# Merging the first two stages of a two-layer graph network kernel on one core

## The chip, the cores and the metric

The kernel is one program on one core of a Trainium2 chip. The metric is device time in microseconds (us) of one execution. Five engines work side by side and are ordered by semaphores alone: PE (TensorE, matrix products and transposes), DVE (VectorE), ACT (ScalarE), POOL (GpSimd, which here mostly issues indirect DMAs) and SP (SyncE, which issues DMAs). ACT and SP issue DMAs through hardware queues, POOL through a software queue.

## The reference

There are 12500 nodes with 128 features and 200000 edges, sorted by `dst`. Two graph layers follow each other, each with a residual and a layer norm. What this case touches is the beginning of the first layer:

```
h   = relu(x @ W_ft + b_ft)              # per node
pos = h[:, :3]
transformed = h[src] @ W_conv + b_conv   # computed per node, gathered per edge
dpos = pos[src] - pos[dst]; dist = norm(dpos, axis=1)
...
msgs = transformed * aberr               # 4 views
agg  = segment_sum(msgs, dst)            # per view, then batch norm, W1, layer norm, W2
x    = layernorm(x + layer0(x)); x = layernorm(x + layer1(x))
```

So each node needs one row of 132 numbers in a table (`node_table`: 128 of `h @ W_conv + b_conv`, 3 of `pos`, one of padding), and each edge needs its `src` and `dst` by partition.

## The kernel before, in words

**Stage one** (lines 314 to 571). The nodes are worked off in 25 quads of four tiles of 128 rows. For a quad SP loads `x_in`; PE transposes its four tiles into the bank `pt` (L451); ACT copies `pt` to `xT` (L516); PE multiplies by `W_ft` into `ph` (L461); ACT makes `hT` from it with bias and relu (L519); PE multiplies `hT` by `w_conv`, which also carries the positions along (L470); DVE copies the positions into `pos_grid` (L551) and writes `row_out` with the bias added (L554); POOL stores `row_out` into `node_table` (L430). All these buffers are double, and PE runs a quad ahead: transposes of quad c, rows of quad c-1, product of quad c. The loop is a hardware loop over pairs of quads, with its first 8 and last quads written out.

The three edge lists come in by ACT's queue at the very start, as rows (`by_row`, 104 partitions, three stretches of 640). They are needed with the edges across the partitions, so behind the last quad DVE casts two of them to f32 (L563), PE turns them in nine rounds of five transposes (L491), and ACT (four fifths, L525) and DVE (one fifth, L566) copy the result to `src_i`, `dst_i` and `ew`. An edge tile is a column of 128 edges; five tiles are a unit, two units a span, and there are 157 spans.

**Stage two** (lines 573 to 696), behind a barrier. DVE finds the first node of each unit and span (`first`, `first2`, `offset`, `steps`), splits `src` into its low and high byte (`src_lo`, `src_hi`), computes every edge's distance from its unit's first node (`slot`), and checks by reductions that the data fit the fast path. PE spreads the first nodes over all partitions, POOL makes small index constants and at the end takes the maximum over the partitions (L607). The result is `sorted_flag`, on which the branch to the fast path hangs.

**Stage three** (from line 700), behind another barrier, is the first edge pass. POOL gathers rows of `node_table` for 6 or 7 of a span's 10 tiles (L900) and scatters sorted records (L913). SP loads two small windows of positions per span (L847) and stores the gathered rows (L854). PE, ACT and DVE work out distances and ranks. Before its first span SP writes zeros over `sorted_table` in 12 DMAs, POOL makes constants (L875 to L887), and DVE clears buffers and prepares `bucket` (high byte of `src`) and `pair` (a number made of `dst` and the low byte of `src`, and a copy of `ew`). POOL may gather span q+2 when DVE has measured span q and the store of span q has landed. The later stages are not touched by the change.

## Time and profile before

| what | us |
|---|---|
| median of 3 runs (4179.52 to 4185.9) | 4181.44 |
| the profiled execution's own time | 4184.93 |
| its span in the trace | 4183.3 |
| PE busy | 3333.1 (80%) |
| DVE busy | 3200.5 (77%) |
| ACT busy | 2819.8 (67%) |
| POOL busy | 2790.1 (67%) |

The span is from the first to the last instruction. A busy share is an average over stages that differ, so it does not tell what holds a given stage. The stages touched here fill the first 160 us or so of the span; the first edge pass goes on to about 1590 us. The idle time of an engine that nobody waits for costs nothing. "Issue" in a row is time in which the engine waited for nothing that the profile shows.

### The profile page before, as it was taken

How to read it: one execution, taken by the hardware profiler on the slowest of the kernel's cores; microseconds unless marked ns; L12 is line 12 of the kernel's file. 1: busy time of each engine (PE TensorE's matmuls, PEld its weight loads, DVE VectorE, ACT ScalarE, POOL GpSimd, SP SyncE). 2: the span in 40 equal slices, each digit the busy share in tenths (PEclk: the TensorE clock that was granted, in tenths of full speed). 3: DMA queues.
4: the chain of work that ended last, by engine and by line, in shares of the span. 5: the costliest groups of instructions: out<-in, count | busy, mean ns of one | idle time of the engine just before them, and what ended most of it. 6: DMA issues, size and time to landing. Idle time of an engine off the chain costs nothing. (4 is left out here: it accounts for less than half of the span.)

```text
span 4183.3 us, 115292 instructions
## 1 busy us (share of the span) xinstructions
PE 3333.1 (80%) x30222; PEld 3071.3 (73%) x30222; DVE 3200.5 (77%) x10216; ACT 2819.8 (67%) x6760; POOL 2790.1 (67%) x2930
## 2 busy tenths in 40 slices
PE   6478777777777771788888817885999999999998
PEld 4367666666666660688888806775999999999998
DVE  2788888888888888888888885665777777777776
ACT  3477777777777772576666603443778787878786
POOL 3477777777777771677777700675777777777775
PEclk9699989999888885899999958997999999999999
DMA  5344444444444441677778783675333333333332
GB/s 159 90 115 122 119 119 120 122 117 122 114 115 114 118 114 21 166 199 193 197 194 200 192 264 121 217 227 160 69 77 74 73 74 73 74 76 75 74 74 55
DMA packets 592007, 522.82 MB, mean 125 GB/s; under 512 B 329973, under 2 KB 485697, under 8 KB 591911
## 3 DMA queue, kind: packets, MB, share of 16 engines
q1 hardware_dynamic: 454310, 291.51, 24.9%
q0 software_dynamic: 94192, 195.52, 20.5%
q10 hardware_dynamic: 43409, 34.66, 2.6%
q8 instruction: 41, 0.67, 0.1%
q14 instruction: 55, 0.45, 0.0%
HBM read 343.60 MB, written 177.79 MB: 125 GB/s over the span
## 5 line engine op out<-in xcount | busy, mean ns | idle before, releaser
L900 POOL DMA_INDIRECT w_src_row<-node_table,w_at_src x1021 | 968.6, 949 | 324.9 <-issue 285.2
L2543 POOL DMA_INDIRECT edge_room<-h_table,g_at_dst x980 | 935.0, 954 | 313.7 <-issue 265.0
L1676 PE MATMUL w_pw<-w_weighed,w_row_in 128*128 128x224 f32 x3140 | 632.9, 360 | 200.6 <-ACT w_weighed L1643 109.7
L1676 PEld LDWEIGHTS w_pw<-w_weighed,w_row_in 128*128 128x128 f32 x3140 | 593.6, 193 | 239.8 <-issue 123.8
L1689 POOL DMA_INDIRECT w_row_in<-node_table,w_at_late x549 | 558.7, 1018 | 215.2 <-issue 149.3
L2674 PE MATMUL g_ps<-edge_room,g_same 128*128 128x129 f32 x3920 | 481.9, 278 | 0.0
L1643 ACT ACTIVATE w_weighed<-w_put,aberr_room 128x56 f32<-128x56 f32 x1570 | 398.4, 329 | 108.1 <-DVE w_put L1607 106.9
L2674 PEld LDWEIGHTS g_ps<-edge_room,g_same 128*128 128x128 f32 x3920 | 454.7, 192 | 0.0
L2774 DVE TENSOR_TENSOR g_pick<-g_sp,g_node_f 128x1024 bf16<-128x1024 f32 x196 | 239.5, 1222 | 259.0 <-PE g_sp L2638 230.8
L2762 DVE TENSOR_SCALAR g_same<-g_iota_f,g_lo,g_record 128x256 f32<-128x256 f32 x1176 | 412.7, 418 | 8.4 <-DVE g_lo L2752 7.9
L2686 PE MATMUL g_ps<-edge_room,g_win_same 128*128 128x129 f32 x3136 | 394.6, 279 | 10.3 <-ACT edge_room L2595 10.3
L1614 DVE TENSOR_TENSOR w_weighed<-w_put,aberr_room 128x280 f32<-128x280 f32 x942 | 368.1, 446 | 41.3
L2686 PEld LDWEIGHTS g_ps<-edge_room,g_win_same 128*128 128x128 f32 x3136 | 367.3, 192 | 10.5 <-issue 10.5
L2107 POOL DMA_INDIRECT early_room<-h_low,pre_at x196 | 186.4, 951 | 280.2 <-DMA h_low<-h 220.8
L956 ACT ACTIVATE w_apart<-w_pr,w_neg_p 56x512 bf16<-56x512 f32 (+1 forms) x471 | 287.8, 611 | 119.7 <-PE w_pr L1034 92.2
L2560 ACT ACTIVATE src_lo<-g_iota_f,g_neg_lo 128x256 bf16<-128x256 f32 x784 | 334.1, 500 | 12.7 <-DVE g_in_win L2735 12.7
L2569 ACT ACTIVATE g_win_same<-src_hi,g_win_record 128x256 f32<-128x256 bf16 x784 | 334.2, 496 | 11.9 <-ACT src_hi L2564 4.5
L2652 PE MATMUL g_pw<-g_held_part,g_pick 128*128 128x128 bf16 x4704 | 297.1, 220 | 36.8 <-DVE g_pick L2774 27.0
L960 ACT ACTIVATE w_pick<-w_apart,w_one_c 56x512 bf16<-56x512 bf16 (+1 forms) x471 | 306.2, 650 | 15.3
L1100 PE MATMUL w_pg<-w_grid_parts,w_pick_lo 128*128 128x147 bf16 x3294 | 316.4, 267 | 0.0
L2652 PEld LDWEIGHTS g_pw<-g_held_part,g_pick 128*128 128x128 bf16 x4704 | 277.4, 98 | 47.9 <-DVE g_pick L2774 35.9
L1087 PE MATMUL w_pd<-w_win_parts,w_pick 56*128 56x9 bf16 x1570 | 63.8, 165 | 297.8 <-ACT w_pick L960 297.8
(325 smaller groups left out, 6749.5 us busy)
## 6 DMA issues: line engine op xcount, KB each, us to landing
gathered<-w_src_row SPq DMA_DIRECT2D x79, 462.0 KB
w_row_in<-gathered SPq DMA_DIRECT2D x79, 462.0 KB
aggT<-w_total SPq DMA_DIRECT2D x157, 224.0 KB
gathered<-w_src_row SPq DMA_DIRECT2D x78, 396.0 KB
w_row_in<-gathered SPq DMA_DIRECT2D x78, 396.0 KB
aggT<-w_zeros ACTq DMA_DIRECT2D x157, 159.5 KB
a_in<-aggT SPq DMA_DIRECT2D x50, 500.0 KB
a_again<-aggT SPq DMA_DIRECT2D x24, 1024.0 KB
```

The lines of the kernel that those rows point to most:

```text
L900: pool.indirect_dma_start(src_row[q.h][:, k, :], None, node_table, bass.IndirectOffsetOnAxis(ap=at_src[q.h][:, k:k + 1], axis=0),).then_in ...
L1614: last = nc.vector.tensor_tensor(weighed[b % 4][:, :, v, :], put[b % 4][:, :, :], aberr[:, v, here].unsqueeze(2).to_broadcast([P, TPU, WIN ...
L1643: last = nc.scalar.activation(weighed[b % 4][:, k, v, :], put[b % 4][:, k, :], ACT.Copy, scale=aberr[:, v, bass.ds(u * TPU + k, 1)])
L1676: last = nc.tensor.matmul(pw[b % 4][:, :, :], row_in[s][:, b % 2 * TPU + k, 0:F], weighed[b % 4][:, k, :, :], start=(k == 0), stop=(k == T ...
L1689: pool.indirect_dma_start(row_in[s][:, 2 * TPU - LATES[s % 2] + a, :], None, node_table, bass.IndirectOffsetOnAxis(ap=at_late[s][:, a:a + ...
L2543: pool.indirect_dma_start(h_row[r][:, j, 0:F], None, h1_table, bass.IndirectOffsetOnAxis(ap=at_dst[r][:, j:j + 1], axis=0),).then_inc(rows ...
L2560: last = nc.scalar.activation(apart[:, j, :], iota_f[:, :], ACT.Abs, bias=neg_lo[q.h][:, r * PW + j:r * PW + j + 1])
L2569: last = nc.scalar.activation(win_same[e][:, j, :], equal[:, j, :], ACT.Copy, scale=win_record[q.h][:, r * PW + j, 1:2])
L2652: last = nc.tensor.matmul(pw[e][:, j, :], pick[e][:, j, i, :], held_part[k][:, r * PW + j, i, :], start=(i == 0 and k == 0), stop=(i == BL ...
L2674: last = nc.tensor.matmul(ps[q.h][t][:, :], same[r][:, j, t * P:(t + 1) * P], rows_of(q, r, j), start=(r == 0 and j == 0), stop=False, ski ...
L2686: last = nc.tensor.matmul(ps[q.h][t][:, :], win_same[e][:, j, t * P:(t + 1) * P], win_row[e][:, j, :], start=False, stop=(r == PARTS - 1 a ...
L2762: last = nc.vector.tensor_scalar(same[r][:, j, :], iota_f[:, :], lo[r][:, j:j + 1], record[r][:, j, 1:2], ALU.is_equal, ALU.mult)
```

## The change

The first two stages become one block.

- **Loads of x.** SP issues the first load of `x` ahead of `w_conv`. `x_in` and `row_out` are four buffers deep instead of two; `xT`, `hT`, `pt` and `ph` become single. ACT issues the edge lists only when the first `x` has landed, `dst` first, and the tails of the lists behind the third quad. POOL issues the weights of later stages when the lists are in.
- **Stores of rows** go from POOL's queue to SP's, in one row with the loads. All loops of the stage are written out.
- **Turning.** The lists are turned in twelve rounds, one behind each of the quads 10 to 21: four transposes for each of three stretches and then three for the last tile of all three. All results are copied by ACT, from a bank of their own.
- **Slots and checks.** What stage two did on DVE is cut into ten pieces, behind the quads 14 to 23. The copies to `src_lo` and `src_hi` go to ACT. The maximum over the partitions is taken by a transpose on PE and a reduction on DVE, so no all-reduce of POOL is left there.
- **Stage three.** `src_hi` takes the place of `bucket`, `src_lo` replaces the subtraction in `pair`, and the copy of `ew` goes. SP loads the windows of the first span ahead of the zeros, and those of each further span one span earlier.

```diff
-            x_in = [tensor(ctx, f"x_in{h}", [P, 4, F]) for h in range(2)]
-            xT = [tensor(ctx, f"xT{h}", [P, 4 * P]) for h in range(2)]
-            pt = [bank(ctx, f"pt{h}", [P, 4 * P]) for h in range(2)]
+            DEEP = 4
+            x_in = [tensor(ctx, f"x_in{i}", [P, 4, F]) for i in range(DEEP)]
+            xT = tensor(ctx, "xT", [P, 4 * P])
+            row_out = [tensor(ctx, f"row_out{i}", [P, 4, ROW]) for i in range(DEEP)]
+            pt = bank(ctx, "pt", [P, 4 * P])
+            turn_room = bank(ctx, "turn_room", [P, 4 * P])
...
+            ROUNDS = 3 * (ET + 1)
+            FIRST_ROUND = 10
 @block.sync
-                sp.wait_ge(conv_cleared, 1)
-                sp.dma_start(w_conv[:, 0:F], W_conv).then_inc(weights_in, 16)
                 def load(q):
-                    after(sp, x_transposed, q.c - 1)
+                    after(sp, x_transposed, q.c - DEEP + 1)
...
+                def store(q):
+                    sp.wait_ge(row_ready, q.c + 1)
+                    for t, k, n in stretches(q):
+                        sp.dma_start(quad_rows(node_table, q, t, k, n),
+                                     row_out[room(q)][0:n, t:t + k, :]).then_inc(row_stored[room(q)], 16)
+                def body(q):
+                    load(q.back(2 - DEEP))
+                    store(q.back(1))
+                load(Quad(0, 0))
+                sp.wait_ge(conv_cleared, 1)
+                sp.dma_start(w_conv[:, 0:F], W_conv).then_inc(weights_in, 16)
+                for c in range(1, DEEP - 2):
+                    load(Quad(c, c % 2))
+                each_quad(body)
 @block.tensor
+                def turn_edges(r):
+                    j, t = r // (ET + 1), r % (ET + 1)
+                    if j < 2:
+                        pe.wait_ge(rows_cast, j + 1)
+                    else:
+                        pe.wait_ge(edges_in[2], 16)
+                    after(pe, turn_taken, r)
...
                 def body(q):
                     transpose_x(q)
                     sum_rows(q.back(1))
                     sum_h(q)
+                    turn_edges(q.c - FIRST_ROUND)
+                    if q.c == FIRST_ROUND + ET + 4:
+                        spread_firsts()
...
+                pe.wait_ge(worst_ready, 1)
+                pe.wait_ge(turn_taken, ROUNDS)
+                nc.tensor.transpose(turn_room[0:1, 0:P], worst[:, 0:1], ident[:, :]).then_inc(worst_turned, 1)
 @block.scalar
+                act.wait_ge(pads_cleared, 3)
+                act.wait_ge(x_loaded[0], 16)
                 for j, (held, given, _) in enumerate(lists):
                     act.dma_start(by_row[j][:, :, :],
...
+                def body(q):
+                    tile(q)
+                    take_turned(q.c - FIRST_ROUND)
+                    if q.c == 2:
+                        load_tails()
+                    if q.c == NQ - 1:
+                        cast_half(0)
+                        cast_half(1)
 @block.vector
+                def body(q):
+                    add_bias(q)
+                    if q.c == 1:
+                        small_constants()
+                    if q.c == FIRST_ROUND - 2:
+                        cast_rows(0)
+                    if q.c == FIRST_ROUND - 1:
+                        cast_rows(1)
+                    if q.c == dst_at:
+                        find_firsts()
...
+                    if q.c == dst_at + 8:
+                        spread_of_windows()
+                        find_half(0, BUCKET - 1)
+                    if q.c == dst_at + 9:
+                        find_half(1, 2 ** 15 - BUCKET)
+                        worst_of_all()
-                nc.gpsimd.partition_all_reduce(worst_all[:, :], worst[:, :], P,
-                                               bass.bass_isa.ReduceOp.max).then_inc(worst_shared, 1)
 stage three, SP
+                    load(Span(fixed, 0))
                     sp.wait_ge(zeros_ready, 1)
...
                     def body(q):
-                        load(q)
+                        load(q.back(-1))
                         store(q.back(1))
 stage three, DVE
-                    chain.link(nc.vector.tensor_scalar(bucket_i[:, :], src_i[:, :], 2 ** 15 - BUCKET, None,
-                                                       ALU.bitwise_and))
-                    chain.link(nc.vector.tensor_copy(bucket[:, :], bucket_i[:, :]))
                     chain.link(nc.vector.scalar_tensor_tensor(
-                        out=pair[:, 0, :], in0=dst_i[:, :], scalar=float(BUCKET), in1=src_i[:, :],
+                        out=pair[:, :], in0=dst_i[:, :], scalar=float(BUCKET), in1=src_lo[:, :],
                         op0=ALU.mult, op1=ALU.add))
-                    chain.link(nc.vector.tensor_tensor(pair[:, 0, :], pair[:, 0, :], bucket[:, :],
-                                                       ALU.subtract))
-                    chain.link(nc.vector.tensor_copy(pair[:, 1, :], ew[:, :]))
```

The next rows are PE's instructions in program order. Before, at the end of stage one: behind the last quad (its last rows are two small ones, L470) come the rounds that turn the lists.

```order
L451 MATMUL pt<-ident,x_in 128x84
L470 MATMUL pr<-w_conv,hT 128x132 x4
L461 MATMUL ph<-xT,w_ft 128x212
L470 MATMUL pr<-w_conv,hT 128x132
L470 MATMUL pr<-w_conv,hT 84x132
L491 MATMUL pt<-ident,by_row_f 128x104 x4
L491 MATMUL ph<-ident,by_row_f 128x104
L491 MATMUL pt<-ident,by_row_f 128x104 x4
L491 MATMUL ph<-ident,by_row_f 128x104
```

Now, from quad 9 on: a round (L525) stands behind the product of each quad from the tenth on.

```order
L490 MATMUL pt<-ident,x_in 128x128 x4
L509 MATMUL pr<-w_conv,hT 128x132 x4
L500 MATMUL ph<-xT,w_ft 128x512
L490 MATMUL pt<-ident,x_in 128x128 x4
L509 MATMUL pr<-w_conv,hT 128x132 x4
L500 MATMUL ph<-xT,w_ft 128x512
L525 MATMUL turn_room<-ident,by_row_f 128x104 x4
L490 MATMUL pt<-ident,x_in 128x128 x4
L509 MATMUL pr<-w_conv,hT 128x132 x4
```

The rounds moved from behind the last quad to between the quads, and write a bank of their own.

The next rows are POOL's. Before, from the last store of stage one to the first gather of stage three: an `ISA` row stands ahead of the all-reduce (L607) and another ahead of the first index constant of stage three (L875).

```order
L430 DMA node_table<-row_out 84x132
L314 UNCONDITIONAL_BRANCH
L180 ISA
L600 UNCONDITIONAL_BRANCH
L602 IOTA count_i 128x1
L604 IOTA count_i 128x56
L607 ISA
L607 ISA worst_all<-worst 128x1
L571 UNCONDITIONAL_BRANCH
L180 ISA
L298 TENSOR_LOAD sorted_flag
...
L873 UNCONDITIONAL_BRANCH
L875 ISA
L875 IOTA w_tile_start_i 128x147
```

Now, from the last small weight to the same constant (L964):

```order
L475 DMA ln_b<-in_L_gnn_ln_bias 128x1 x2
L314 UNCONDITIONAL_BRANCH
L180 ISA
L298 TENSOR_LOAD sorted_flag
L1394 COMPARE_AND_BRANCH
L962 UNCONDITIONAL_BRANCH
L964 IOTA w_tile_start_i 128x147
```

The stores of the rows, the all-reduce and both `ISA` rows beside it are gone from POOL; the index constants of the old stage two stand near its start.

## Rows read from the trace of the kernel before

**Rows 1.** Windows by stage: us, busy (x) of five engines, PEclk, DMA share, GB/s
```profile
0.00:20.24 20.24, 0.00 (x0) 0.03 (x1) 0.24 (x5) 0.02 (x1) 4.65 (x18) 1.00 0.84 192
96.20:107.90 11.70, 9.08 (x45) 7.39 (x45) 5.34 (x12) 7.58 (x9) 2.07 (x2) 0.54 0.11 34
107.90:129.80 21.90, 1.84 (x4) 0.92 (x4) 18.22 (x47) 0.56 (x1) 0.92 (x3) 0.50 0.00 0
129.80:153.10 23.30, 0.00 (x0) 0.00 (x0) 16.11 (x41) 0.69 (x5) 11.48 (x14) 0.50 0.42 136
```

**Rows 2.** Groups by line, POOL, 140 to 1592 us: busy, mean ns | idle before
```profile
L900 POOL DMA_INDIRECT w_src_row<-node_table,w_at_src x1021 | 968.6, 949 | 324.9 <-issue 285.2 <-DVE edge_room L1242 25.4 <-DVE w_at_cell L1282 6.4
L913 POOL DMA_INDIRECT sorted_table<-w_rec_sb,w_at_cell x109 | 103.0, 945 | 54.1 <-issue 47.6 <-DMA sorted_table<-w_rec_sb,w_at_cell 5.2 <-DVE w_at_cell L1282 1.2
```

**Rows 3.** DMA queues, 5 to 20 us: packets, MB, share of 16 engines
```profile
q10 hardware_dynamic: 1017, 1.92, 57.1%
...
q1 hardware_dynamic: 1170, 0.52, 18.8%
```

**Rows 4.** DMA issues, 0 to 260 us: count, KB each, median us to landing
```profile
node_table<-row_out POOLq DMA_DIRECT2D x24, 264.0 KB, 3.5
...
b_ft_c<-in_L_gnn_b_ft SPq DMA_DIRECT2D x1, 0.5 KB, 6.9
```

**Rows 5.** Timeline of the first quads: start, duration, instruction, [idle before]
```profile
20.24 1.09 PE L451 MATMUL pt<-ident,x_in 128*128 128x128 f32 x4 [20.24 <-DMA x_in<-in_x]
...
26.20 2.13 PE L470 MATMUL pr<-w_conv,hT 128*128 128x132 f32 x8
```

**Rows 6.** Timeline of one late quad, PE and ACT
```profile
87.92 1.02 PE L461 MATMUL ph<-xT,w_ft 128*128 128x512 f32 x2
...
88.98 0.69 ACT L519 ACTIVATE hT<-ph,b_ft_c 128x512 f32<-128x512 f32 x1 [1.64 <-PE ph L461]
89.56 0.58 ACT L516 COPY xT<-pt 128x512 f32<-128x512 f32 x1
...
90.72 1.02 PE L461 MATMUL ph<-xT,w_ft 128*128 128x512 f32 x2
```

**Rows 7.** Timeline of the last quad and of the turning
```profile
91.16 0.14 PEld L451 LDWEIGHTS pt<-ident,x_in 128*128 128x128 f32 x1 [0.24 <-issue]
...
95.98 0.28 DVE L554 TENSOR_TENSOR row_out<-pr,bias_conv_all 84x132 f32<-84x132 f32 x1
...
100.53 0.92 PE L491 MATMUL pt<-ident,by_row_f 104*128 104x104 f32 x4
...
105.25 1.81 ACT L525 COPY ew<-pt 128x416 f32<-128x416 f32 x2 [0.50 <-PE ph L491]
```

**Rows 8.** Timeline of stage two, DVE's slots
```profile
116.91 1.78 DVE L649 TENSOR_TENSOR edge_room<-dst_i,pb_base 128x1570 f32<-128x1570 int32 x1
```

**Rows 9.** Timeline of the beginning of stage three
```profile
131.31 0.20 ACT L934 COPY w_at_src<-src_i 128x7 int32<-128x7 int32 x1 [22.85 <-PEq L181]
...
138.64 0.27 POOL L875 IOTA w_tile_start_i<- 128x147 int32 x1 [9.03 <-issue]
...
140.20 0.23 DVE L1146 CAST w_before_b<-w_before_f 128x128 bf16<-128x128 f32 x1 [3.23 <-POOL w_before_f L887]
...
146.19 1.80 DVE L1167 TENSOR_TENSOR w_pair<-w_pair,w_bucket 128x1570 f32<-128x1570 f32 x1
...
149.03 0.98 DVE L1170 COPY w_pair<-ew 128x1570 f32<-128x1570 f32 x1
...
166.72 0.94 POOL L900 DMA_INDIRECT w_src_row<-node_table,w_at_src  x1 [7.15 <-DVE edge_room L1242]
```

**Rows 10.** Timeline in the middle of stage three: the 96th span's split and store
```profile
1004.71 1.81 SPq L847 DMA_DIRECT2D w_pos_win<-node_table  x2
...
1005.10 0.16 DVE L1183 TENSOR_TENSOR w_win_parts<-w_win_rest,w_win_parts 56x6 bf16<-56x6 f32 x1
...
1013.33 0.38 SPq L854 DMA_DIRECT2D gathered<-w_src_row  x1
```

More of the change, by code:

```diff
@@ L419, in _ @@
                        for b in range(ZB)])
-                def store(q):
-                    if isinstance(q.c, int) and q.c < LEAD:
-                        some = -(-len(later) // LEAD)
-                        for to, of in later[some * q.c:some * (q.c + 1)]:
-                            pool.dma_start(to, of).then_inc(later_in, 16)
-                    if missing(q):
-                        return
-                    gate(pool, row_ready, q.c + 1, pool_passed)
-                    for t, k, n in stretches(q):
-                        pool.dma_start(quad_rows(node_table, q, t, k, n),
-                                       row_out[q.h][0:n, t:t + k, :]).then_inc(row_stored[q.h], 16)
-                quads(pool, store)
-                for q in (Quad(NQ - 2, (NQ - 2) % 2), Quad(NQ - 1, (NQ - 1) % 2)):
-                    pool.wait_ge(row_stored[q.h], landed(q))
+                for j in range(3):
+                    pool.wait_ge(edges_in[j], 16)
+                for to, of in later:
+                    pool.dma_start(to, of).then_inc(later_in, 16)
                 pool.wait_ge(later_in, 16 * len(later))
@@ L447, in transpose_x @@
                         return
-                    pe.wait_ge(x_loaded[q.h], landed(q))
-                    after(pe, xT_ready, q.c - 1)
+                    pe.wait_ge(x_loaded[room(q)], came(q))
+                    after(pe, xT_ready, q.c)
                     for t, n in enumerate(sizes(q)):
-                        last = nc.tensor.transpose(pt[q.h][:, t * P:t * P + n], x_in[q.h][0:n, t, :],
+                        last = nc.tensor.transpose(pt[:, t * P:t * P + n], x_in[room(q)][0:n, t, :],
                                                    ident[0:n, 0:n])
@@ L470, in sum_rows, with spread_firsts @@
                         last = nc.tensor.matmul(pr[q.h][t // 2][0:n, t % 2, :],
-                                                hT[q.h][:, t * P:t * P + n], w_conv[:, :],
+                                                hT[:, t * P:t * P + n], w_conv[:, :],
                                                 start=True, stop=True)
                     last.then_inc(row_summed, 1)
+                def turn_edges(r):
+                    if not 0 <= r < ROUNDS:
+                        return
+                    j, t = r // (ET + 1), r % (ET + 1)
[4 more added lines that the diff above has]
+                    after(pe, turn_taken, r)
+                    pieces = [(t, k) for k in range(TPU - 1)] if t < ET else [(m, TPU - 1) for m in range(ET)]
+                    for at, (m, k) in enumerate(pieces):
+                        last = nc.tensor.transpose(
+                            turn_room[:, at * P:at * P + EU],
+                            by_row_f[j][:, m, :].rearrange("u (p k) -> u k p", k=TPU)[:, k, :],
+                            ident[0:EU, 0:EU])
+                    last.then_inc(edges_turned, 1)
+                def spread_firsts():
+                    pe.wait_ge(first_ready, 1)
+                    nc.tensor.matmul(pb_win, ones[:, :], win_first_f[:, :], start=True, stop=True)
+                    nc.tensor.matmul(pb, ones[:, :], first[:, :], start=True, stop=True)\
+                        .then_inc(first_spread, 1)
                 def body(q):
@@ L520, in tile, with take_turned @@
+                    nc.scalar.activation(hT[:, 0:m], ph[:, 0:m], ACT.Relu,
                                          bias=b_ft_c[:, 0:1]).then_inc(hT_ready, 1)
-                quads(act, tile)
-                for r in range(3 * ET):
+                def take_turned(r):
+                    if not 0 <= r < ROUNDS:
+                        return
+                    held, t = lists[r // (ET + 1)][0], r % (ET + 1)
                     act.wait_ge(edges_turned, r + 1)
-                    nc.scalar.copy(by_tile(r)[:, 0:TPU - 1, :],
-                                   pt[r % 2][:, :].rearrange("p (k u) -> p k u", u=P)[:, :, 0:EU])\
-                        .then_inc(most_taken, 1)
@@ L538, in _ @@
                 dve.wait_ge(grid_cleared, 1)
+                chain = Chain(dve, vector_step)
                 def add_bias(q):
@@ L544, in add_bias @@
                     dve.wait_ge(row_summed, q.c + 1)
-                    if not (isinstance(q.c, int) and q.c < 2):
-                        dve.wait_ge(row_stored[q.h], landed(q.back(2)))
+                    if q.c >= DEEP:
+                        dve.wait_ge(row_stored[room(q)], came(q.back(DEEP)))
                     for b in range(-(-len(r) // 2)):
```

384 lines of the change are left out of this document (197 added, 187 removed).

## The prediction, as it stood before the changed kernel was run

> **What bounds the kernel now.** I read the windows by stage first, then the timeline of the first 170 us, then the POOL groups of stage three. The reader should see four stretches in which little is done at a time. For 20.24 us PE does nothing while the DMA engines are 84% busy [rows 1]: it waits for the first `x_in` [rows 5], which shares the engines with the edge lists. Quads then follow each other every 2.80 us (90.72 - 87.92) [rows 6], and nothing in them waits long. Then 11.7 us go to turning the lists at half the clock (granted 0.54, the lower level of 1.2 GHz), and 21.9 us to stage two, in which DVE is 18.22 us busy and PE, ACT and POOL nearly idle [rows 1]. At last 23.3 us pass from the flag to the first PE work of stage three, with DVE 16.11 us busy [rows 1]. These are chains on the path to the end: every engine waits for them.
>
> In stage three POOL sets the pace. From 140 to 1592 us its 1130 indirect DMAs are 1071.6 us busy and 332.8 us more are "issue"; for other work they wait only some 46 us [rows 2]. So a stage three that begins earlier should end earlier by as much, if its pace stays. What follows stands behind barriers and is shifted with it.
>
> **The start of the quads.** SP now issues `w_ft`, `b_ft_c`, the first x, `w_conv`; the lists wait until that x has landed. I put the issue at 2 us (an estimate: the third DMA of SP). The nearest row for 256 KB is the store of 264 KB, 3.5 us to landing [rows 4], so 5.5 us is the early bound. The late bound is 1.4 + 6.9 = 8.3 us, from `b_ft_c`, which landed that late beside the lists [rows 4]. I take 6.0, as no list is under way now. Gain 20.2 - 6.0 = 14.2 us.
>
> By the Trainium skill (DMA: Bandwidth & Descriptors, Anatomy of one DMA) a software-queue DMA costs about 2.0 us plus its bytes over 436 GB/s, 2.6 us for 256 KB; the row of 264 KB has 3.5. With 2.6 the sum below would be 0.9 us shorter. The measurement decides, so it stays.
>
> **x behind the lists.** Once the lists run, x shares the engines with them: from 5 to 20 us queue q10 (lists) moved 1017 packets of 1.9 KB and q1 (weights and x) 1170 of 0.44 KB, so about as many packets but a fifth of the bytes, 35 GB/s [rows 3]. The lists are 2.34 MB; with POOL's weights held back I give them 185 GB/s, 13 us, so they end near 19 us. x of the quads 1 to 3 is queued ahead of the first store and needed at about 11, 15 and 18 us, that of quad 4 at 21 us, and it can only be issued behind that store. I expect quads 1 and 2 in time and a stall of 1.3 us at 3 or 4. Bounds: 0 (all in time) to 6 us (everything waits for the lists' end). ACT's three tail issues behind quad 2 lie in it too.
>
> **The quads with rounds.** From the first to the last transpose of the quads it is 91.16 - 20.24 = 70.9 us [rows 5, 7]. Making `xT`, `hT`, `pt` and `ph` single costs nothing: in PE's order the rows of quad c-1 are done before the product of quad c, and the copies of a quad are over before the next transposes. A round now follows the product. ACT becomes the chain there: relu begins 1.06 us behind the product's start, the copy 0.58 us behind it (89.56 - 88.98), both as now [rows 6], and a take of 0.91 us (half of 1.81) [rows 7] stands between them; 1.06 + 0.58 + 0.91 + 0.58 and a little handing over is 3.3 instead of 2.8, so +0.5 a round and 6.0 for 12. PE's own four transposes, 0.92 us at the low clock [rows 7], halve to 0.46, which agrees. Bounds per round: 0.2 (mostly beside PE's waits) and 0.92 (the low clock stays), 2.4 to 11 us in all. Spreading the first nodes adds half of the 1.84 us that PE was busy with them at 0.50 [rows 1], 0.9. The last transposes start at 6.0 + 70.9 + 1.3 + 6.0 + 0.9 = 85.1 us.
>
> **The tail.** Before, DVE ended 5.1 us behind that point (95.98 + 0.28 - 91.16) [rows 7]. Now its pieces ride along. They are stage two's 18.2 us [rows 1] less two casts of about 0.98 that go to ACT. A piece such as the slots takes 1.78 [rows 8], and the bias work of a quad about 1.0, so most fit under 3.3. The last three are heavier (some 2.5, 2.7 and 2.0) and come when quads take 2.8 again: 10.2 us of work in 8.9, and a little from before. I take 2.0 us of lag (bounds 0 and 4). DVE ends at 92.2; ACT's two casts, the transposed maximum and the flag lie beside the last stores. These now go out by SP: two issues and a landing, 3.3 us (3.5 for the large one [rows 4]). Then barrier and branch, 1.5 us as before (131.31 against the window's 129.8) [rows 1, 9]. Stage three begins at 97.0 instead of 131.3: gain 34.3.
>
> **Stage three's beginning.** DVE loses an AND, a cast and a copy, 0.98 us each by the copy's row, and a subtraction of 1.80 [rows 9]; with two memsets and the steps between, 5.1 us. POOL began only at 138.64, after 9.03 us of "issue", and DVE waited 3.23 us for POOL's constants [rows 9]. In POOL's order an `ISA` row stands ahead of that first constant and one ahead of the all-reduce; I read both as a change of POOL's code for the all-reduce and back. They are gone, so DVE's 3.23 goes too. Sum 8.3 us. The 13 gathers of the first two spans then start some 7 us earlier as well, and the next gather, which waited 7.15 us for DVE's first measured span [rows 9], moves with DVE. Bounds: 5.1 (POOL starts late all the same) to 10.
>
> What SP does one span earlier costs nothing: the windows of span q+2 now stand ahead of the store of span q and wait for its split. The 96th split ended at 1005.3, two loads take 1.81 us of issue and about 1.2 to read their bases, so by 1008.3 they are out, and the store went only at 1013.33 [rows 10]: 5 us of room.
>
> **Sum.** 34.3 + 8.3 = 42.6 us. The profiled execution took 4184.93 us; that gives 4142.3. It lay 3.5 us over the median of 4181.44, so the median should be 4138.8: I forecast 4139.
>
> **Rivals.**
> - *The lists starve x.* The stall reaches 6 us, and three more quads run at the low clock at 2.5 us each: 12 us less gain, 4151. For it: a fifth of the bytes [rows 3]; against it: three x are queued ahead. 12%.
> - *DVE sets the end of the stage.* If the pieces, with each wait for the step before, hardly fit between the quads, the tail grows by some 14 us of the 18.2 [rows 1]: 4153. Against it: bias work of 1.0 in 3.3 leaves room. 8%.
> - *The low clock, which would be slower.* Place: all quads. In the first ones the rows took 2.13 us and the transposes 1.09 [rows 5]. If that stays, PE needs 1.09 + 2.13 + 2 x 1.02 = 5.3 us a quad and 0.92 a round: 24 x 5.3 + 11 + 1.8, on 6.0 and with 8.4 + 3.3 + 1.5 behind, puts stage three at 159, 28 us later than now; less 8.3, the time is 4181 + 19 = 4200. It decides from about 17 slow quads on. Against it: PE now has rounds between quads and less idle time. 5%. The Trainium skill (TensorE: Matmul & The Clock Gate, The HAM clock gate) says that the clock follows how busy the array has lately been, and hence starved quads would hold it down; here the clock was granted at 0.54 right behind the quads, when PE had waited about 2 us [rows 1], so it does fall.
> - *Stage three's pace gives it back.* If the store went later than its room allows, POOL's gathers would wait 0.27 us in each of 157 spans, 42 us: 4181, no change. Against it: the 5 us of room [rows 10]. 3%.
>
> **How the numbers follow.** The forecast has 72%; its own range is 4130 to 4148. My term bounds add to 9 us more gain and 17 us less; they will not all go one way, and profile and median differ by 3.5. With the first two rivals taken in, the range is 4128 to 4154. Faster by over 0.2% (8.4 us, about what a measurement of this kernel tells from no change) are the forecast and the first two rivals, 92%; within 0.2% 3%; slower 5%.
>
> **What would show it.** PE's first transposes at 6 us; none of the quads 1 to 9 with a wait for `x_in` over 2 us; 3.3 us between products of the quads 11 to 21 at clock 1.00, with ACT as releaser; DVE's flag near 93 us; the first ACT copy of stage three at 97; POOL's constants within 1 us of it; the third span's first gather at about 124 (166.7 - 42.6); and the end of the first pass near 1547 instead of 1590. I am wrong if PE's start is over 10 us, if the granted clock in 20 to 85 us is below 0.9, or if the distance from the third span to the end of the pass has changed by more than 5 us.

## The result, and the profile after

The changed kernel takes 4138.57 us, median of 4 runs (4137.43 to 4143.48). The kernel before took 4180.48 in the same runs (4176.29 to 4185.9). The ratio is 0.9901, with a 95% interval from 0.9884 to 0.9918. The forecast was 4139 us and faster. The time came as said. One step, the stall for x, did not: its size was far off, and the sum came out only because four other steps were off the other way.

The profiled execution has a span of 4135.8 us (4183.3 before). Its windows by stage, with the columns of [rows 1]:

```profile
0.00:5.12 5.12, 0.00 (x1) 0.03 (x1) 0.24 (x5) 0.02 (x1) 2.83 (x17) 1.00 0.35 89
5.12:93.75 88.63, 74.68 (x394) 52.63 (x394) 39.55 (x149) 42.04 (x65) 11.66 (x21) 0.95 0.70 182
93.75:96.73 2.98, 0.00 (x0) 0.00 (x0) 0.00 (x1) 0.00 (x1) 0.00 (x0) 0.50 0.14 38
96.73:110.38 13.65, 0.00 (x0) 0.00 (x0) 11.43 (x35) 0.68 (x5) 10.00 (x15) 0.50 0.69 231
```

PE now waits 5.12 us where it waited 20.24. The turning and stage two, 33.6 us in [rows 1], have no window of their own any more. They lie in the second one, whose granted clock is 0.95. And stage three needs 13.65 us to its first PE work where it needed 21.92 (153.23 - 131.31). Its first PE work before the change:

```profile
153.23 1.05 PE L1034 MATMUL w_pr<-ident_b,w_slots 128*56 128x128 bf16 x8 [40.75 <-DVE w_grid_parts L1183]
```

The timeline of the first quads, all engines, answers [rows 5]:

```profile
2.85 1.54 SPq L402 DMA_DIRECT2D x_in<-in_x  x3
...
5.12 1.08 PE L490 MATMUL pt<-ident,x_in 128*128 128x128 f32 x4 [5.12 <-DMA w_conv<-in_L_gnn_W_conv]
...
15.10 0.51 SPq L402 DMA_DIRECT2D x_in<-in_x  x1
...
19.53 0.59 ACT L573 COPY xT<-pt 128x512 f32<-128x512 f32 x1 [1.25 <-issue]
...
24.69 1.53 POOL L475 DMA_DIRECT2D w<-in_L_gnn_W  x2 [20.57 <-DMA by_row<-in_edge_weight]
...
25.23 1.12 PE L490 MATMUL pt<-ident,x_in 128*128 128x128 f32 x4 [3.93 <-DMA x_in<-in_x]
26.13 1.97 PE L509 MATMUL pr<-w_conv,hT 128*128 128x132 f32 x8
...
35.49 0.60 PE L490 MATMUL pt<-ident,x_in 128*128 128x128 f32 x4
```

PE's start waits last for `w_conv`. The first x had landed before: ACT, which waits for it, issued the first list at 4.79. The x of the quads 1 to 3 (x3) goes out at 2.85 and is there in time. That of quad 4 (the fifth, as quads count from 0) is issued at 15.10, behind the first store, and lands only at 25.2, 10.1 us later. PE stands 3.93 us for it, after a copy that ACT began 1.25 us late because it was issuing the three tails. Quad 4 then runs at the low clock: its rows take 1.97 where 1.17 is usual. The lists, the last of which POOL waits for, end at about 24.7.

The eighth transposes of before, for comparison, in its timeline of PE:

```profile
43.41 0.60 PE L451 MATMUL pt<-ident,x_in 128*128 128x128 f32 x4
```

From the first transposes to these it took 23.17 us (43.41 - 20.24 of [rows 5]); now it takes 30.37 (35.49 - 5.12). The stall is the difference, 7.2 us. Of it 5.0 us lie between the transposes of the quads 3 and 4 (7.85 us, 2.81 before), 1.9 in the two quads behind that, and 0.3 ahead of it. What the DMA queues did meanwhile, from 5 to 20 us, as in [rows 3]:

```profile
q10 hardware_dynamic: 876, 2.10, 67.6%
q1 hardware_dynamic: 1853, 0.92, 22.4%
```

A round between two late quads, PE and ACT, against [rows 6]:

```profile
46.72 0.60 PE L525 MATMUL turn_room<-ident,by_row_f 104*128 104x104 f32 x4
46.92 0.69 ACT L576 ACTIVATE hT<-ph,b_ft_c 128x512 f32<-128x512 f32 x1 [1.64 <-PE ph L500]
47.16 0.60 PE L490 MATMUL pt<-ident,x_in 128*128 128x128 f32 x4
47.51 0.92 ACT L591 CAST dst_i<-turn_room 128x416 int32<-128x416 f32 x1
...
48.21 0.65 ACT L573 COPY xT<-pt 128x512 f32<-128x512 f32 x1
...
50.30 0.60 PE L490 MATMUL pt<-ident,x_in 128*128 128x128 f32 x4
```

Quads with a round of four transposes follow each other in 3.14 us (50.30 - 47.16), 0.34 more than the 2.80 of [rows 6]. ACT's take (0.92) stands between relu and copy, as the prediction had it. The copy, though, begins 1.29 us behind relu's start (48.21 - 46.92), where 0.58 + 0.91 = 1.49 were counted: neighbours on ACT overlap a little more.

The end of the stage and the beginning of the next, against [rows 7] and [rows 9]:

```profile
86.87 0.14 PEld L490 LDWEIGHTS pt<-ident,x_in 128*128 128x128 f32 x1 [0.24 <-issue]
...
92.64 0.28 DVE L633 TENSOR_TENSOR row_out<-pr,bias_conv_all 84x132 f32<-84x132 f32 x1
...
93.15 0.14 DVE L782 TENSOR_SCALAR sorted_flag<-worst_all 1x1 int32<-1x1 f32 x1
...
96.73 0.20 ACT L1023 COPY w_at_src<-src_i 128x7 int32<-128x7 int32 x1 [3.30 <-PEq L181]
96.73 0.26 POOL L964 IOTA w_tile_start_i<- 128x147 int32 x1 [60.38 <-POOLq L181]
...
110.38 1.05 PE L1123 MATMUL w_pr<-ident_b,w_slots 128*56 128x128 bf16 x8 [17.67 <-DVE w_grid_parts L1260]
...
123.89 0.94 POOL L989 DMA_INDIRECT w_src_row<-node_table,w_at_src  x1 [7.72 <-DVE edge_room L1319]
...
1546.32 0.90 POOL L1002 DMA_INDIRECT sorted_table<-w_rec_sb,w_at_cell  x1 [2.02 <-DMA sorted_table<-w_rec_sb,w_at_cell]
```

POOL's first constant now starts in the same moment as ACT's copy; before it stood 7.33 us behind it [rows 9]. The third span's gather comes 42.83 us earlier than the one of [rows 9], and the last scatter of the pass 43.45 us earlier than this one of before:

```profile
1589.77 0.90 POOL L913 DMA_INDIRECT sorted_table<-w_rec_sb,w_at_cell  x1 [2.03 <-DMA sorted_table<-w_rec_sb,w_at_cell]
```

Stage three itself neither won nor lost: busy and idle time of its two POOL groups, 96 to 1549 us, are those of [rows 2] within 2 us each:

```profile
L989 POOL DMA_INDIRECT w_src_row<-node_table,w_at_src x1021 | 966.8, 947 | 326.4 <-issue 289.2 <-DVE edge_room L1319 22.9 <-DVE w_at_cell L1359 6.7
L1002 POOL DMA_INDIRECT sorted_table<-w_rec_sb,w_at_cell x109 | 103.7, 951 | 52.2 <-issue 46.5 <-DVE w_at_cell L1359 3.7 <-DMA sorted_table<-w_rec_sb,w_at_cell 2.0
```

### The profile page after: what moved, and what is told of

Its sections match the earlier page's. It is cut to its first block and busy times, and to the rows that moved or that the text cites. A ratio compares the mean times of both kernels' runs of the same rounds, so it can differ in the third digit from the quotient of the medians.

```text
span 4135.8 us, 115058 instructions
## 1 busy us (share of the span) xinstructions
PE 3317.3 (80%) x30223; PEld 3061.7 (74%) x30223; DVE 3186.4 (77%) x10202; ACT 2823.3 (68%) x6765; POOL 2766.9 (67%) x2903
```

## The experiments

My theory was that the gain consists of work that starts earlier or rides between quads, plus two savings at the beginning of stage three, and that all of it comes out at the end because nothing behind depends on it. The rivals differed from step to step. Each run is placed by its own landmarks: the start of stage three, its first PE work, and the third span's first gather. Single runs of a kernel spread over up to 14.5 us, which is why the landmarks decide and not the total. A landmark comes from one profiled execution, though: in the four whose code is the same up to stage three (the changed kernel twice and two of the experiments), that stage began at 94.8 to 97.4 us.

### One more x ahead of the lists

```diff
-                    load(q.back(2 - DEEP))
+                    load(q.back(1 - DEEP))
...
-                for c in range(1, DEEP - 2):
+                for c in range(1, DEEP - 1):
```

> The changed kernel, but SP loads x one quad deeper: the load of quad c+3 is issued ahead of the store of quad c-1, so that of quad 4 goes out right behind the first transposes (about 6.5 us) instead of behind the first store (18.1). Theory (late issue): in the changed kernel PE waited 3.9 us for the x of quad 4 and then ran about one quad at the low clock, 7 us in all; with the earlier issue the wait falls under 1 us, stage three begins 5 to 7 us before 96.7 (at 90 to 91.5), and the median is 4132 to 4134. Rival (bytes): the lists take their share whatever is queued; 1.28 MB of x, 2.3 MB of lists and two stores by 20 us are too much, the wait only moves to quad 5 or 6 and stage three begins at 95 to 97.

Measured: 4134.29 us (4133.25 to 4147.75), ratio 0.9891 (0.9874 to 0.9907). From the timeline of PE:

```profile
21.87 0.66 PE L490 MATMUL pt<-ident,x_in 128*128 128x128 f32 x4
27.85 0.71 PE L490 MATMUL pt<-ident,x_in 128*128 128x128 f32 x4 [3.09 <-DMA x_in<-in_x]
```

The wait has only moved on by one quad, to the x that SP issued at 15.81 behind its first store: 12.0 us to landing. The lists end at 27.5, 2.9 us later than before this edit. Stage three starts 0.9 us earlier, at 95.82. So depth alone didn't remove the stall in this execution. It is the slowest of the four, 10.2 us longer than that of the changed kernel, but not by its start: its pass took 4.1 us more and the part behind the pass 7.3 us more. The median is 4.3 us under that of the changed kernel, as the theory had it. Whether the wait stood in the three faster executions as well, no trace shows.

### The lists first, as before

Here ACT issues the three lists at once instead of behind the first x.

```diff
-                act.wait_ge(pads_cleared, 3)
-                act.wait_ge(x_loaded[0], 16)
                 for j, (held, given, _) in enumerate(lists):
                     act.dma_start(by_row[j][:, :, :],
...
...
+                act.wait_ge(pads_cleared, 3)
                 act.wait_ge(weights_in, 48)
```

> The changed kernel, but ACT issues the edge lists at the very start as the kernel before does. Theory (the start of the quads is on the path): PE's first transposes move from 5.1 to between 15 and 20 us, the later stall of 7 us is gone as the lists are then in, and stage three begins at 96.7 + 10 to 15 - 7 = 100 to 105; the median is 4142 to 4147. Rival (the stage is bound by DMA bytes as a whole, not by its start): the lost time is made up and stage three begins within 2 us of 96.7.

Measured: 4143.7 us (4142.09 to 4146.77), ratio 0.9913. PE's first transposes in its timeline:

```profile
18.10 1.09 PE L490 MATMUL pt<-ident,x_in 128*128 128x128 f32 x4 [18.10 <-DMA w_conv<-in_L_gnn_W_conv]
```

PE starts 13.0 us later than in the changed kernel. There is no wait for x any more, and stage three starts at 103.78, 7.05 us later. The order of the loads is therefore worth 13.0 us at the front and costs 6 of them again by the stall, so 7 are left.

### The all-reduce back on POOL

The maximum over the partitions is taken by POOL's all-reduce again, instead of PE's transpose and a reduction on DVE.

```diff
+                pool.wait_ge(worst_ready, 1)
+                nc.gpsimd.partition_all_reduce(worst_all[:, :], worst[:, :], P,
+                                               bass.bass_isa.ReduceOp.max).then_inc(worst_turned, 1)
...
-                nc.tensor.transpose(turn_room[0:1, 0:P], worst[:, 0:1], ident[:, :]).then_inc(worst_turned, 1)
...
-                chain.link(nc.vector.tensor_reduce(worst_all[:, :], turn_room[0:1, 0:P], axis=AX.X, op=ALU.max))
```

> The changed kernel, but the maximum over the partitions is taken by POOL's all-reduce again, in place of PE's transpose and DVE's reduction. Theory (the ISA rows beside the all-reduce are a change of POOL's code that takes some 7 us): POOL's first constant of stage three comes 7 us behind the stage's first ACT copy instead of with it, DVE waits about 3.2 us for the constants, and the third span's first gather comes 30.4 us behind the stage's start instead of 27.2. Rival (POOL was late for another reason, such as the stage's end): POOL begins within 1 us of ACT and the distance stays 27.2.

Measured: 4140.78 us in one run. Timeline from the beginning of stage three:

```profile
96.48 0.20 ACT L1022 COPY w_at_src<-src_i 128x7 int32<-128x7 int32 x1 [3.31 <-PEq L181]
103.32 0.27 POOL L963 IOTA w_tile_start_i<- 128x147 int32 x1 [10.69 <-issue]
104.88 0.23 DVE L1234 CAST w_before_b<-w_before_f 128x128 bf16<-128x128 f32 x1 [2.75 <-POOL w_before_f L975]
...
112.89 1.05 PE L1122 MATMUL w_pr<-ident_b,w_slots 128*56 128x128 bf16 x8 [22.14 <-DVE w_grid_parts L1259]
```

POOL's constants are late again, by 6.84 us, and DVE waits 2.75 us for them. The first PE work stands 16.41 us behind the start instead of 13.65, and the third span's gather 29.91 instead of 27.16. Both have moved by those same 2.75 us. So of the 6.84 us on POOL DVE hides all but 2.75. That the all-reduce brings the delay is shown; that the delay is a change of POOL's code is a reading of the `ISA` rows that no run tests by itself.

### DVE's four passes over all edges back

The bucket numbers are computed and subtracted again before the first span, as in the kernel before.

```diff
+                bucket = tensor(ctx, "w_bucket", [P, NU * TPU], BF16)
...
+                    chain.link(nc.vector.tensor_scalar(bucket_i[:, :], src_i[:, :], 2 ** 15 - BUCKET, None,
+                                                       ALU.bitwise_and))
+                    chain.link(nc.vector.tensor_copy(bucket[:, :], bucket_i[:, :]))
...
+                    chain.link(nc.vector.tensor_tensor(pair[:, 0, :], pair[:, 0, :], bucket[:, :],
+                                                       ALU.subtract))
...
+                    chain.link(nc.vector.tensor_copy(pair[:, 1, :], ew[:, :]))
```

> The changed kernel, but DVE prepares bucket and both halves of pair in stage three as the kernel before does. Theory (DVE's preamble is the path of stage three's start): from the stage's first ACT copy to PE's first matmul 18.7 us instead of 13.65, and the third span's first gather 32.3 us behind the start instead of 27.2; the first pass ends 5 us later relative to the start. Rival (POOL's gathers pace it from the start): PE begins later, but the end of the first pass stays within 1 us of the changed kernel's relative to the stage's start.

Measured: 4139.0 us in one run. The first PE work, timeline:

```profile
116.03 1.06 PE L1125 MATMUL w_pr<-ident_b,w_slots 128*56 128x128 bf16 x8 [22.67 <-DVE w_grid_parts L1274]
```

Stage three began at 97.37 there, so this is 18.66 us behind it, 5.01 more than 13.65. The gather moved by 4.99. At the last scatter, where the theory expected 5, 2.95 were left. The 2 us in between lie within what the pass varies by: from the third span's gather to the last scatter it took 1420.4 us here and 1420.4 to 1426.6 in all profiled executions. So whether the 5 us reach the end whole isn't shown, and a single total (4139.0) can't tell.

### SP's old order of windows

```diff
-                    load(Span(fixed, 0))
                     sp.wait_ge(zeros_ready, 1)
...
-                        load(q.back(-1))
+                        load(q)
                         store(q.back(1))
```

> The changed kernel, but SP loads the position windows in stage three in the old order: those of the first span behind the zeros, the others not a span ahead. Theory (there was room of some 5 us either way): from the start of stage three to the third span's first gather 27.2 us and to the last scatter 1449.6 within 3 us, as in the changed kernel; no wait of DVE for a window over 0.5 us. Rival (the windows behind the zeros come late): DVE waits for the first window, and the third span's first gather is 2 us or more later.

Measured: 4140.06 us in one run. From the start of stage three (94.81) it is 13.66 us to the first PE work and 27.02 to the gather, against 13.65 and 27.16. The pass from that gather to the last scatter took 1420.9 us, against 1422.4. No effect shows either way. Up to stage three its code is that of the changed kernel, so its start, 1.9 us earlier, shows how the stall varies: there PE waited 3.21 us for x, and the transposes of the next quad already took 0.60 us again, where the profiled execution of the changed kernel has 1.06.

### The lists spread over the quads

The deeper prefetch of the first experiment stays, and ACT issues `dst` behind the first x as now, `src` only behind quad 3, the tails behind quad 5 and the edge weights behind quad 7.

```diff
-                    load(q.back(2 - DEEP))
+                    load(q.back(1 - DEEP))
...
+                load_list(0)
...
-                    if q.c == 2:
+                    if q.c == 3:
+                        load_list(1)
+                    if q.c == 5:
                         load_tails()
+                    if q.c == 7:
+                        load_list(2)
```

> x a quad deeper as in e1_deep, and the three lists apart: dst when the first x has landed, src behind quad 3, ew behind quad 7 (the tails behind quad 5). Theory (it is the bytes of all three lists at once that starve x; e1 only moved the wait to quad 5): PE waits for no x over 1 us, the clock does not fall between quads 2 and 24, and stage three begins at 90 to 91.5 instead of 95.8 (e1) and 96.7 (changed kernel); the median is 4130 to 4134. Rival (the store on SP's row ahead of x, or ACT's issues, makes the wait): one of 3 us stays somewhere and stage three begins at 94 to 96.

Measured: 4134.78 us (4130.63 to 4138.47), ratio 0.9891. Its DMA queues from 5 to 20 us:

```profile
q1 hardware_dynamic: 4202, 2.10, 53.6%
q10 hardware_dynamic: 325, 0.80, 23.1%
```

And its timeline, PE and ACT:

```profile
24.77 0.60 PE L490 MATMUL pt<-ident,x_in 128*128 128x128 f32 x4
28.50 0.60 PE L490 MATMUL pt<-ident,x_in 128*128 128x128 f32 x4
...
89.71 0.20 ACT L1030 COPY w_at_src<-src_i 128x7 int32<-128x7 int32 x1 [3.29 <-PEq L181]
```

With one list under way instead of three, x and weights get 2.10 MB in the 15 us instead of 0.92. No quad waits for x. The eighth transposes stand 23.44 us behind the first, 0.3 more than before the change, and that with ACT's issue of the tails in it (28.50 - 24.77 is 3.73, 0.93 above the pace). Stage three starts 7.0 us earlier than in the changed kernel. As the deeper prefetch alone left the wait standing, the stall was the lists' doing, and it could be avoided. The totals say less: the median is 3.8 us under that of the changed kernel, just outside the 4130 to 4134 expected, and no better than that of the first experiment. What the 7.0 us are worth in time is left to the comparison on one chip below.

### The rounds behind the quads

Loads as in the changed kernel, but the turning, the pieces and the casts come after all quads instead of between them.

```diff
-            FIRST_ROUND = 10
+            FIRST_ROUND = NQ
...
-                for c in range(NQ + 3):
+                for c in range(NQ + 16):
...
-                    if q.c == NQ - 1:
+                    if q.c == NQ + 15:
```

> The changed kernel, but the twelve rounds of turning begin behind the last quad, and the pieces of DVE and the casts follow them, all written in the same way. Theory (turning and pieces are hidden between the quads nearly whole): quads then take 2.80 us instead of 3.13 for 12 of them, 4 us less, but some 13 us of rounds at the low clock and 16 us of pieces stand behind them, so that stage three begins at 119 to 125 instead of 96.7 and the median is 4160 to 4168. Rival (most of the gain is that two barriers, the all-reduce and doubled work are gone, not the hiding): stage three begins before 110.

Measured: 4162.64 us in one run. Timeline:

```profile
117.17 0.14 DVE L782 TENSOR_SCALAR sorted_flag<-worst_all 1x1 int32<-1x1 f32 x1
...
120.09 0.20 ACT L1023 COPY w_at_src<-src_i 128x7 int32<-128x7 int32 x1 [2.13 <-PEq L181]
```

The last bias of its quads stands at 87.93, 4.7 us earlier than with rounds between them, but the flag comes 29 us behind it. Stage three starts 23.4 us later. This is the largest single part of the gain: 23 of the 34.6 us by which stage three starts earlier come from the place of the work, not from less of it. PE's clock is part of that price: from 100 to 117 us, among the last rounds and pieces, it was granted at 0.50.

### Earlier rounds, and where the casts stand

The spread lists, with the rounds from quad 8 on and, in a first version, ACT's two casts of `src` moved in behind the quads 21 and 23.

```diff
-            FIRST_ROUND = 10
+            FIRST_ROUND = 8
...
-                    if q.c == NQ - 1:
+                    if q.c == NQ - 4:
                         cast_half(0)
+                    if q.c == NQ - 2:
                         cast_half(1)
```

> As e6_spread_lists, and the rounds begin behind quad 8 instead of 10, so DVE's pieces end with quad 21, and ACT casts the halves behind quads 21 and 23. Theory (DVE lagged about 1 us at the end of the quads because the heavy pieces fall into the last ones): the last bias work ends 5.1 us behind the last quad's first transposes instead of 6.05, the flag stands before it, and stage three begins 1 to 2 us before that of e6, at 89 to 90; the median is 4129 to 4133. Rival (the pieces then collide with the rounds and the casts hold ACT up): the last quads take over 3.0 us and the start is not earlier than in e6.

Measured: 4138.07 us (4136.63 to 4142.54), ratio 0.9897. That is no gain over the spread lists, and stage three starts at 93.67, 4.0 us later than there. The timeline of ACT shows where:

```profile
74.98 0.69 ACT L579 ACTIVATE hT<-ph,b_ft_c 128x512 f32<-128x512 f32 x1 [1.64 <-PE ph L500]
77.70 1.50 ACT L598 CAST src_lo<-half_i 128x1570 bf16<-128x1570 int32 x1 [2.03 <-DVE half_i L749]
79.11 0.58 ACT L576 COPY xT<-pt 128x512 f32<-128x512 f32 x1
```

The copy `xT` of the next quad should follow relu at once. It stands behind a cast that waits 2.03 us for a piece of DVE and then takes 1.50. PE gets its next product 3.0 us late (79.74, where the pace of 2.80 gives 76.7), and from 80 to 84 us its granted clock is 0.60. One kernel more had the earlier rounds alone, and the casts back behind the last quad.

> As e6_spread_lists, with the first round behind quad 8 instead of quad 10, and both casts of src left on ACT behind the last quad, where e6 has them. In e8_best the same earlier rounds came together with casts moved to quads 20 and 22, and its stage three began at 93.67, 4.0 us later than e6. Theory (the casts were the cause: in e8 ACT's first cast waited 2.03 us for DVE's half_i while the copy xT of the next quad stood behind it): quads follow every 3.13 us during the rounds and 2.80 us before and after, no ACT wait for half_i between quads, the last bias work at about 85.6 and stage three at 89 to 90, as e6 (89.71), perhaps a few tenths earlier as DVE has fewer pieces left at the end; time 4134 to 4136. Rival (the earlier rounds themselves cost it, as turns then compete with x or DVE's pieces fall behind): stage three at 92 to 94 and the time 4137 to 4139.

Measured: 4128.04 us (4124.57 to 4135.78), ratio 0.9881 (0.9864 to 0.9897). Its timeline:

```profile
84.33 0.28 DVE L640 TENSOR_TENSOR row_out<-pr,bias_conv_all 84x132 f32<-84x132 f32 x1
...
88.70 0.20 ACT L1030 COPY w_at_src<-src_i 128x7 int32<-128x7 int32 x1 [2.74 <-PEq L181]
```

Stage three starts at 88.70. With the same rounds the moved casts had cost 5.0 us (93.67 - 88.70), and the earlier rounds are worth 1.0: DVE has no pieces left when the last rows come, so the last bias stands at 84.33 instead of 85.64. The time is 6 us below the 4134 to 4136 expected.

### Side by side

Until here the versions were compared only through the kernel before. The changed kernel and the last version then ran on one chip in the same runs.

> The changed kernel itself, beside e11 on one chip, since e6 and e9 were so far compared with it only through the kernel before. Theory (a wait for x at quad 4 stands in it in each run and costs what e6 wins): stage three at 95 to 98, time 4137 to 4141, a wait for x_in of 3 to 6 us at quad 4. Rival (the wait is a chance of some runs and the gain of e9 one of its chip): no wait, and the time within 2 us of e11's.

> The same kernel as e9_earlier_rounds, in the same runs as e10. Theory: stage three near 88.7, 7 to 9 us ahead of e10's, and the time 6 to 10 us shorter, 4129 to 4133. Rival (what stage three starts earlier is partly lost behind it): the start is 7 to 9 us earlier and the time less than 5 us shorter.

Measured: the changed kernel 4138.3 us (4132.7 to 4140.93, ratio 0.9901), the last version 4126.97 us (4126.61 to 4129.64, ratio 0.9879, 0.9862 to 0.9895). It beats both kernels: each of its four times lies below each of the changed kernel's. Of the two timelines, first the changed kernel:

```profile
24.74 1.12 PE L490 MATMUL pt<-ident,x_in 128*128 128x128 f32 x4 [4.35 <-DMA x_in<-in_x]
```

The wait stands in this run too, and stage three starts at 95.93. In the last version it starts at 88.37:

```profile
88.37 0.20 ACT L1030 COPY w_at_src<-src_i 128x7 int32<-128x7 int32 x1 [2.80 <-PEq L181]
```

That is 7.6 us earlier, as the theory had it, but the time is 11.3 us shorter, more than it allowed (6 to 10). The third span's gather is still 7.6 us ahead (115.53 against 123.10), the last scatter 8.3 (1538.72 against 1547.03). The spans of these two executions differ by 12.4 us, so 4.1 come from behind the first pass, whose code is the same in both. Why is open: this last part took 2585.7 to 2597.3 us in the profiled executions, with no edit that touches it. Both profiled executions of the last version lie at its short end.

## Why the prediction was right, and where it was not

The forecast, faster and 4139 us, held. Its steps, against the profiled execution:

| step | predicted | measured |
|---|---|---|
| PE's first transposes | 6.0 us | 5.12 |
| stall for x in the first quads | 1.3 (0 to 6) | 7.2 |
| 12 rounds and the spreading | 6.9 (3.3 to 11.9) | 3.6 |
| last transposes | 85.1 | 86.87 |
| from there to DVE's last bias | 7.1 | 6.05 |
| stores, landing, barrier | 4.8 | 3.81 |
| stage three starts | 97.0 | 96.73 |
| its beginning shorter by | 8.3 | 8.27 |
| third span's gather | 124 | 123.89 |
| last scatter of the pass | near 1547 | 1546.32 |

**The stall was mis-sized; this is the step that failed.** "I expect quads 1 and 2 in time and a stall of 1.3 us at 3 or 4." The place was right, the size was not, and 7.2 us is above even the upper bound of 6. In the six profiled executions with the same code there, the stall was 5.2 to 7.6 us, above the bound in five. The lists were given 185 GB/s and an end near 19 us; issued from 4.79 on, they ended at 24.7, so their 2.40 MB (0.80 a list, not 0.78) took 19.9 us, 121 GB/s. The x of quad 4 was needed at about 21 us, and the prediction named no price for its way: issued at 15.10, it took 10.1 us. And the term held nothing for the clock, which fell for a quad behind the wait; the prediction kept that for the rival "The lists starve x", priced at 12 us less gain. That rival came about in half: 5.9 us less, one quad that waited, and one that ran at the low clock instead of three. Spreading the lists took the stall away, while deeper loads alone left the wait, which shows the lists as its cause.

**The rounds were oversized.** The 0.5 us a round came from ACT's chain: 1.06 + 0.58 + 0.91 + 0.58 and a little handing over, 3.3 us. The trace has 3.14 for a round of four transposes. From PE's product to relu, on to the take, to the copy and to the next product, the starts lie 1.16, 0.59, 0.70 and 0.70 us apart. So the take was counted at its full 0.91 where the copy begins 0.70 us behind it. For all 12 rounds with the spreading it is (86.87 - 35.49) - (91.16 - 43.41) = 3.6 us, where 6.9 were forecast. Half a microsecond of that difference is the loop, which is written out now: against the run with the rounds behind the quads, which has it written out too, they cost 4.15 us.

**Start, lag and stores.** These were each about 1 us too dear. PE started at 5.12, ahead of the early bound of 5.5 that came from the store of 264 KB [rows 4]. The first x, issued at 1.83, took at most 2.96 us, and PE waited last for `w_conv`, which the prediction did not have on the path. DVE lagged 1.0 us, not 2.0. That 1.0 is its pieces: in the last version, where they are done before the last quad, the last bias ends 1.25 us sooner behind the last transposes than with the spread lists alone. SP's last issue ended at 93.77, 0.85 us behind the last bias, and landing, barrier and branch took 2.96 more.

By the table, 5.9 us too little and 0.9 + 3.3 + 1.0 + 1.0 too much leave -0.3 us. Stage three starts 0.3 us earlier than forecast because the errors cancel. A reader should trust the single steps no further than the table does.

**What held.** DVE's work before the first span was priced at 5.1 us from single rows [rows 9]; undoing it cost 5.01. The delay of POOL was put to the all-reduce, worth DVE's wait of 3.23; the all-reduce alone brought back 2.75, which shows it as the cause. The two together come to 7.8 of the 8.27. With SP's old order of windows the pass ran at the same pace, so the new order cost nothing, as forecast. And the pace of stage three stayed: 1422.43 us from the third span's gather to the last scatter, against 1423.05.

**The sum.** The span is 47.5 us shorter: 43.5 at the last scatter, and 4.0 from behind it, which is within the variation of that part and not explained by any step. The profiled execution (4137.43) was 4.9 us under the 4142.3 forecast for it. This time it lay 1.1 us under the median, where the one of before lay 3.5 above it, so median and forecast meet better than the two profiled executions do. That they meet within 0.4 us is therefore luck twice over: errors of 6 us cancel within the first stage, and the 4.0 us from behind the pass are offset by where the two profiled executions lie in their spread. Of the signs named beforehand one failed, "none of the quads 1 to 9 with a wait for `x_in` over 2 us": it was 3.93. None of the signs of being wrong came: the granted clock from 20 to 85 us was 0.95, and from 35 to 84 us, in the quads with rounds, 1.00, with no wait of PE for DVE there.

From 5 to 20 us the queue of the lists moved 876 packets of 2.4 KB (2.10 MB) and had 67.6% of the engines' time; the queue of x and weights moved 1853 packets of 0.5 KB (0.92 MB) and had 22.4%. The Trainium skill (DMA: Bandwidth & Descriptors, Queues, rings and completion order) says that each DMA engine goes round the queues that have work and takes a whole packet, typically 9 to 17 descriptors, from one before it turns to the next. The trace agrees in direction, as both queues moved side by side and the one with the larger pieces got more of the bytes. Even turns it does not show, as the counts are two to one, and whether what the profile counts as a packet is a packet of that page no run shows.

## What to carry to other kernels

A transfer that many engines wait for should not share the DMA engines with a large one that is needed later. Hold the large one back not only until the first small one has landed, but piece by piece behind the work that it would hold up: here that brought the start of stage three forward by 7 us, as much as was left of the reordering itself. Work that rides between the iterations of a loop can cost little. The rounds and pieces moved the last bias by 4.7 us here, and behind the quads they cost 23.4 us more. This holds as long as no instruction that waits for another engine stands ahead of the loop's own chain on its queue: moving two casts so cost 5.0 us. And when a forecast lands on the time, compare its steps all the same: here one was off by 6 us and hidden by four others.

## What the runs showed of the hardware

- Beside three lists in packets of 2.4 KB, the queue of x and weights moved 61 GB/s (0.92 MB in 15 us); beside one list it moved 140 GB/s (2.10 MB). A load of 256 KB took 10.1 and 12.0 us from issue to landing beside three lists.
- With no all-reduce ahead of it, POOL's first constant begins together with stage three. With one, it begins 6.84 us later, though the all-reduce's result was used 3.8 us before stage three began.
- Behind the wait for x, PE was at the low level of its clock (1.2 GHz) for about a quad. In six executions with waits of 3.2 to 5.8 us the rows behind it took 1.96 or 1.97 us instead of 1.17. How long it stayed differs: from 26.4 to 29.0 us the granted clock was 0.50 in the changed kernel and 0.86 in the run with the old windows, and the transposes of the next quad took 1.06 us in one execution, 0.84 in another and 0.60 in the other four.
- ACT casts 1570 int32 per partition to bf16 in 1.50 us; DVE did such a cast in 0.98 in the kernel before.
